# Cross-attention with a mixture of experts: the query stack stored group first and head second

**Profile.** How to read it: one execution, slowest core, us unless ns; L and a number is a source line. 1 busy time by engine, 2 the same in 40 slices (tenths; PEclk the granted TensorE clock), 3 DMA queues, 4 the chain that set the end, 5 groups by cost and what they waited for, 6 DMA issues and landing times.

```text
span 1107.9 us, 32396 instructions
## 1 busy us (share of the span) xinstructions
PE 1029.4 (93%) x10544; PEld 756.1 (68%) x10545; DVE 759.5 (69%) x2084; ACT 769.2 (69%) x1088; POOL 245.8 (22%) x324
## 2 busy tenths in 40 slices
PE   4599999999999999999999999999999999499990
PEld 2477776777677777676777777777677776299980
DVE  3557777777777777777777777777777777444433
ACT  1487777777877777787777787777777777144430
POOL 2711111111111111111111111111111111145454
PEclk8699999999999999999999999999999999699995
DMA  6645555555545545555555555555555544022216
GB/s 177 199 150 169 169 168 169 170 169 174 170 171 169 171 164 167 170 171 172 172 172 173 173 172 174 174 174 174 174 174 174 174 155 143 23 70 65 61 47 178
DMA packets 144308, 172.71 MB, mean 156 GB/s; under 512 B 32224, under 2 KB 88548, under 8 KB 144276
## 3 DMA queue, kind: packets, MB, share of 16 engines
q1 hardware_dynamic: 139380, 165.67, 45.5%
q0 software_dynamic: 4896, 6.63, 2.2%
HBM read 36.83 MB, written 22.08 MB: 53 GB/s over the span
## 4 chain that ended last, share of the span: by engine, by line
PE 90%; DMA 3%; SPq 2%; DVE 1%; issue 1%; ACT 1%; POOL 0%; POOLq 0%; DVEq 0%; ACTq 0%
PE scores L735 31%; PE o_sum L747 26%; PE scratch L672 7%; PE scratch L661 7%; PE scores L854 5%; PE scores L865 5%; PE scratch L656 4%; DMA x_all<-in_x_dram 1%; PE scratch L708 1%; SPq L528 1%; PE scratch L666 1%; SPq L447 1%; PE scratch L713 1%; ACT probs L949 1%; PE scratch L729 1%
## 5 line engine op out<-in xcount | busy, mean ns | idle before, releaser
L949 ACT ACTIVATE probs<-scores 128x800 f32<-128x800 f32 (+1 forms) x640 | 615.0, 974 | 166.4 <-PE scores L735 163.5
L735 PE MATMUL scores<-q_stack,k_stack 128*128 128x400 f32 x1536 | 414.3, 379 | 14.2 <-DVE mask_f L1081 11.3
L1094 DVE TENSOR_SCALAR probs<-probs 128x800 f32<-128x800 f32 (+1 forms) x640 | 396.2, 654 | 19.3 <-ACT probs L949 14.8
L735 PEld LDWEIGHTS scores<-q_stack,k_stack 128*128 128x128 f32 x1536 | 247.5, 189 | 115.0 <-issue 103.8
L747 PE MATMUL o_sum<-probs,v_both 128*17 128x200 f32 x6144 | 316.0, 335 | 0.1
L747 PEld LDWEIGHTS o_sum<-probs,v_both 128*17 128x17 f32 x6144 | 151.0, 97 | 132.4 <-issue 72.5
L615 POOL DMA_INDIRECT expert_rows<-rows,row_atu x64 | 75.6, 1182 | 405.4 <-DVE row_atu L1191 357.8
L672 PE MATMUL scratch<-w_turned,ctxT 128*128 128x128 f32 x768 | 102.1, 276 | 0.0
L672 PEld LDWEIGHTS scratch<-w_turned,ctxT 128*128 128x128 f32 x768 | 100.5, 193 | 0.2 <-ACT q_full L917 0.2
L1007 DVE CAST k_hi<-k_full 128x512 fp32r<-128x512 f32 (+1 forms) x93 | 38.3, 412 | 81.8 <-ACT k_full L913 81.8
L1032 DVE COPY v_both<-scratch 128x512 f32<-128x512 f32 x93 | 64.4, 692 | 41.3 <-PE scratch L672 41.3
(11 more groups left out here) (145 smaller groups left out, 771.6 us busy)
## 6 DMA issues: line engine op xcount, KB each, us to landing
k_stack<-k_hi SPq DMA_DIRECT2D x192, 256.0 KB, 2.5
k_stack<-k_lo SPq DMA_DIRECT2D x192, 256.0 KB, 2.6
expert_rows<-fill SPq DMA_DIRECT2D x32, 406.2 KB
xT_and_ctx<-in_ctx_dram SPq DMA_DIRECT2D x16, 704.0 KB
ctx_nat<-in_ctx_dram SPq DMA_DIRECT2D x16, 704.0 KB
q_rep<-q_parts SPq DMA_DIRECT2D x128, 50.0 KB, 1.9
q_stack<-q_rep SPq DMA_DIRECT2D x128, 50.0 KB
v_both<-expert_rows SPq DMA_DIRECT2D x57, 65.0 KB, 1.8
```

The source lines that it names most:

```text
L735: last = nc.tensor.matmul(score_banks(c)[:, m, :], k_stack[p][:, g, t * P:(t + 1) * P], q_stack[p][:, :, g, :], start=True, stop=True)
L949: nc.scalar.activation(probs_of(c), score_banks(c), ACT.Exp, scale=SCALE).then_inc(exp_ready, 1)
L1094: nc.vector.tensor_scalar(chunk, chunk, LOW, HIGH, ALU.max, ALU.min).then_inc(probs_ready, 1)
```

**Timings so far.**

- time, median of 3 runs: 1108.33 us (1107.67 to 1108.5)
- profiled execution: its span: 1107.9 us
- PE (TensorE matmul) busy: 1029.4 us, 93%
- PEld (weight load) busy: 756.1 us, 68%
- DVE (VectorE) busy: 759.5 us, 69%
- ACT (ScalarE) busy: 769.2 us, 69%
- POOL (GpSimd) busy: 245.8 us, 22%
- DMA packets: 144,308, of which 32,224 under 512 B

**Computes.**

```python
# x (32, 100, 128), context (32, 1444, 128), 16 heads of 8 channels, all float32
def cross_attention(Q, K, V, mask, W_q, W_k, W_v, W_o):
    q = (Q @ W_q.T).reshape(B, -1, 16, 8).transpose(0, 2, 1, 3)
    k = (K @ W_k.T).reshape(B, -1, 16, 8).transpose(0, 2, 1, 3)
    v = (V @ W_v.T).reshape(B, -1, 16, 8).transpose(0, 2, 1, 3)
    scores = einsum('bhqd,bhkd->bhqk', q, k) / sqrt(8)
    e = where(mask, exp(clip(scores, -50, 50)), 0)
    return (einsum('bhqk,bhkd->bhqd', e / sum(e), v) -> (B, 100, 128)) @ W_o.T
x = x + cross_attention(layernorm(x), context, context, mask, W_q, W_k, W_v, W_o)
# then x = x + the two best of 8 experts (128 -> 512 -> 128, gelu), weighted by the gate
```

**Modification.** The tile `q_stack` has its two middle dimensions swapped: group, head, query in place of head, group, query. The transfers that fill it and the score matmul that reads it follow. For one group the 400 columns (4 heads x 100 queries) were four runs of 100 elements, 400 elements apart; now they are one run of 400. A transfer for one head wrote one run of 1600 B in each partition; now it writes four of 400 B, 1600 B apart.

```diff
-        q_stack = [sb(f"q_stack{p}", [P, HG, GROUPS, SQ], F32R) for p in range(2)]
+        q_stack = [sb(f"q_stack{p}", [P, GROUPS, HG, SQ], F32R) for p in range(2)]
...
                 for h in range(HG):
-                    sp.dma_start(q_stack[p][h * R:(h + 1) * R, h, :, :].bitcast(F32),
+                    sp.dma_start(q_stack[p][h * R:(h + 1) * R, :, h, :].bitcast(F32),
                                  q_rep[h * R:(h + 1) * R, :, :].bitcast(F32)).then_inc(q_stacked, 16)
...
                     last = nc.tensor.matmul(score_banks(c)[:, m, :],
                                             k_stack[p][:, g, t * P:(t + 1) * P],
-                                            q_stack[p][:, :, g, :],
+                                            q_stack[p][:, g, :, :],
                                             start=True, stop=True)
```

**Predicted.** The prediction took TensorE to bound the kernel where the change acts; 1536 score matmuls x 20 ns = 31 us saved, less a little returning as waits for exponentials, gave 1080 us, 8 times in 10 between 1071 and 1110.

**Effect.** Change in run time: -0.18%.

The changed kernel took 1107.05 us (median of 14 runs, 1104.62 to 1108.37) against 1108.82 us before (14 runs, 1107.67 to 1110.69): a ratio of 0.9982 with a 95% interval of 0.9975 to 0.9990, a gain of 1.1 to 2.8 us. The forecast was 1080 us, so its direction held and its size didn't. The interval is that of this one series: in two others the same kernel before took 1107.89 us (7 runs) and 1107.77 us (15 runs), so a gain of 1.8 us is little more than what series differ by.

A forecast was written before the change was run, and what follows sets the result against it.

The forecast's parts named there:

- That TensorE bounds the kernel: Where the change acts: PE 93% busy, 90% of the chain of waits on it; ScalarE and VectorE 69% busy each.
- 31 us of saving: On TensorE: 1536 score matmuls x 20 ns, less a little that comes back as waits for exponentials.
- a step of 190 ns for a score matmul: What one score matmul occupies on TensorE, from steps between runs of 3, 4 and 5 (0.81, 1.00, 1.18 us).
- an ideal of 167 ns: Time of a score matmul's one pass of 400 fp32r columns at the full 2.4 GHz, one column a cycle.
- the four pieces: Score matmul's read of moving columns: four pieces of 100 would explain some 20 ns, as 5 ns a piece.
- the weight load: Score matmul: doesn't explain the 20 ns, as value projections load 128x128 weights too and follow every 0.11 us.
- The rival of the forecast: Score matmul: fp32r itself costs the 20 ns, time stays at 1108 us; nearly as likely, within 0.2%: 0.36.
- The price of the transfers: Transfers into the query stack: rows of 400 B for 1600 B, 12,288 more packets on 144,308, off the path.
- The way to a slower kernel: Packets hold up key stacking on the same queue; TensorE waits 0.3 us a batch, 10 us, 1118 us; slower: 0.10.

**Why the direction was right and the size wrong.**

The forecast was 1080 us, 8 times in 10 between 1071 and 1110; the kernel took 1107.05 us. That TensorE bounds the kernel held. It was busy 93% of the span before and after, and 91% of the chain of waits lies on it after; ScalarE and VectorE weren't in the way, as ScalarE still waited 163.0 us for scores (163.5 before).

The main cause of the outcome: reading 400 moving columns in four pieces of 100 costs TensorE almost nothing more than reading them in one. Steps between score matmuls went from 183.3 to 182.4 ns, 0.9 ns for each (an estimate of 1.4 us for 1536 of them), and the stretch from the first to the last of them from 899.2 to 897.8 us. With four score matmuls in place of each one the two layouts stepped every 182.5 and 182.1 ns and took 1953.6 and 1950.4 us. That is why a change that was forecast at 31 us of saving brought 1.8 us (0.9982, interval 0.9975 to 0.9990).

The forecast read a step of 190 ns for a score matmul, set an ideal of 167 ns against it, and gave the difference to the four pieces; 1536 x 20 ns made the 31 us. It failed in this step: "some 20 ns are unexplained, and four pieces of 100 columns would explain them as 5 ns a piece". In place of 20 ns the runs showed 0.4 to 0.9 ns for the pieces. Two things were wrong in it.

- The gap was made too large. 190 ns was read off the spans of runs of 3, 4 and 5 matmuls, rounded to 10 ns. The spans of 3 and 5 (0.81 and 1.18 us) alone give 185 ns, the starts in the trace 183. Against the forecast's 167 ns (an estimate: 400 columns, one in each cycle of 2.4 GHz; the granted clock was 1.00 of full speed in this stretch) there were 16 ns to explain, not 23. That alone would still have left a forecast of over 20 us.
- What was left was given to the pieces because one alternative, the weight load, had been ruled out. The rival of the forecast, that fp32r itself takes this long and the time stays at 1108 us, was called nearly as likely; it came within 1 us of the outcome, and it is what the runs bear out as far as they go: neither one piece (182.4 ns) nor a quarter of the weight columns (182.0 ns) took the step below 182 ns. That the weight load isn't the reason was right. Whether the 15 ns are fixed in each matmul or spread over its columns stays open: a matmul of 200 columns stepped every 110 to 112 ns in most places, but there the load of 128x128 weights very likely is the floor.

The direction came out right by little: the read in one piece does give something, but a twentieth of what was forecast, and hardly more than the runs can tell from nothing. That is nearer to luck than to merit of the forecast.

The price of the transfers was right. The packets rose by 12,288 to 156,596, an issue took 616 ns for 586, the key stacking behind it landed 0.1 us later (2.6 and 2.7 us), and the changed transfers alone, with the old way of reading, took 1108.06 against 1107.77 us (ratio 1.0001, 0.9992 to 1.0010). The way to a slower kernel, key stacking held up until TensorE waits, didn't happen: the forecast's 10 us for it would stand out in these times.

The profiled executions differ by 4.3 us, more than the change brings. 1.8 us of that lie ahead of the first score matmul, where the load of the input was waited for 8.4 us instead of 10.8, and 1.1 us behind the last. Neither part goes with the layout as far as the traces show: with the same changed transfers, five other kernels started their first score matmul at 41.1 to 42.0 us, the kernel before at 41.9. The 1.4 us in the middle are what can go with the layout. They agree with the measured 1.1 to 2.8 us; that a read in one piece is the whole of it is likely, as the transfers alone brought nothing, but at under 1 ns a matmul the mechanism isn't shown further.

**What to carry to other kernels.**

In this kernel moving columns in runs of 100 elements streamed almost as if they lay in one run (0.4 to 0.9 ns on a matmul of 182), and even 400 single elements cost only 30 ns. Runs of lengths between 1 and 100 weren't measured. Before a gap between a measured step and an ideal one is put down to one cause, double the thing or take steps from starts rather than from rounded spans: ruling out one rival doesn't prove the next. A forecast with two causes at nearly even chances for the same nanoseconds has two likely times, and its range should say how little is between them.

**What the runs showed of the hardware.**

- An fp32r matmul of 128x128 weights and 400 columns follows the one before it after 182 ns at the full clock, with 128 or 32 weight columns; with columns that are all apart, after 213 ns.
- With 200 columns most steps are 110 to 112 ns, and the weight loads follow each other at the same distance. The first of them behind a matmul of 400 columns steps 92 ns, and that one 201.
- The first score matmul of a run holds up its second for 282 ns, 99 more than the later ones. On the weight-load queue there is often an idle gap in front of a run, here in the kernel before:

```profile
513.83 0.84 PEld L735 LDWEIGHTS scores<-q_stack,k_stack 128*128 128x128 f32 x5 [0.33 <-issue]
```

  With three matmuls of 32 weight columns added ahead of each score matmul, instead of three of 128 (loads of 108 in place of 188 ns), the first step of a run fell from 279 to 223 ns, and the kernel took 1924.63 in place of 1950.38 us. Why the first step is long isn't shown beyond that its weight load is part of it. The wait for an exponential, which stands ahead of this load in the kernel, isn't enough: where a second chunk follows inside a run, its load carries such a wait too, and its first matmul still follows after 183 ns (113 places in the trace of the kernel before). There are some 16 runs in each batch (counted in the trace), 16 x 32 x 99 ns = 51 us in all, an estimate of far more than the pieces cost; no kernel here tried to take it away.
